# Experts of a language-model tower: the downward products and the scaling of rows placed ahead of the next expert's work, and the spectrum's combination placed behind the first five experts

## The chip, the cores and the metric

One core of a Trainium2 chip runs the whole program; the other cores are idle. The metric is device time in microseconds (us). The time before is 1597.18 us, the median of 3 runs (1595.27 to 1597.63).

## The reference, cut to what matters

The tower embeds 8 x 1024 tokens into 128 channels, applies a linear-attention block with an MLP, then a mixture of experts, then a state-space convolution (S4) and a last small mixture. The change touches the mixture of experts and the work on the S4 spectrum that runs beside it:

```python
logits = x_flat @ Wr                                  # 8192 tokens, 8 experts
probs = jax.nn.softmax(logits, axis=0)
vals, idx = jax.lax.top_k(probs.T, C)                 # 1024 tokens of each expert
selected = x_flat[idx]
h = jax.nn.gelu(jnp.einsum('ecd,edf->ecf', selected, W1) + b1[:, None, :], approximate=False)
out_e = jnp.einsum('ecf,efd->ecd', h, W2) + b2[:, None, :]
weighted = vals[..., None] * out_e
output = jnp.zeros_like(x_flat).at[idx.reshape(-1)].add(weighted.reshape(-1, Dd))
...
k00, k01, k10, k11 = cau(a0 * b0), cau(a0 * b1), cau(a1 * b0), cau(a1 * b1)
at_roots = c_scale[None, :] * (k00 - k01 * k10 / (1.0 + k11))    # the "combination"
K = jnp.fft.ifft(at_roots, n=L, axis=1).real.astype(u.dtype)
```

## The kernel before, in words

The function `moe_experts` handles the eight experts one after the other. Each engine has a program of its own, written out by hand, and semaphores tie them together. For expert e, the steps are:

- **places(e)** (DVE, L1573 to L1587): builds one-hot masks of the chosen tokens from `part16`, `blk16` and two iota tables, all in SBUF.
- **find(e)** (PE, L1675): 64 matmuls turn the masks into a list of 1024 token numbers. **take_list(e)** (DVE, L1591, L1593) copies the list out of PSUM.
- **gather(e)** (POOL, L1558): 8 indirect DMAs fetch the chosen rows of 128 channels and 8 probabilities from DRAM into `sel`, 128 rows each. Two buffers alternate, so gather(e+2) waits until PE has turned `sel` of expert e and until DVE has taken its weights.
- **weights(e)** (DVE, L1598): copies the probabilities out of `sel` into `wt`.
- **turn(e)** (PE, L1683): 8 transposes; ACT copies the result to `selT` (L1650).
- **up(e)** (PE, L1694): 8 products of 512 columns; ACT applies GELU with the bias (L1658) into `hid`.
- **down(e)** (PE, L1703, L1705): 8 groups of four products and one bias product, into `po`, in two halves.
- **y(e)**, the scaling of rows (DVE, L1630): 8 instructions multiply `po` by `wt` into the buffer `y`, in two halves, each of which counts up `s_out`.
- **add(e)** (POOL, `add_rows`, L1485): 8 indirect DMAs add the rows of `y` to `acc` in DRAM. Before the first of them POOL waits until the adds of expert e-1 have landed, since two experts can hold the same token.

PE's order in round e is up(e), find(e+3), turn(e+1), down(e). DVE's is take_list(e+3), places(e+4), some parts of the combination, weights(e+1), y(e). POOL's is gather(e+2), then add(e); it has issued gather(0) and gather(1) ahead of the rounds. SP loads an expert's weights as soon as the down product of the expert two before it is done, and behind the last weights the two tables of waves (L1544) and, once the combination is done, the table of the forward transform (L1546).

The combination (`ssm_combine`) is DVE work that nothing in the experts needs. It has 2 halves of 8 parts each. The table `PARTS` says how many parts DVE does in the round of each expert:

```python
PARTS = (1, 1, 1, 2, 4, 4, 3, 0)
```

Behind the last expert PE computes the spectrum from the waves (`ssm_spectrum`, L2290 to L2293, then L2268), DVE folds it (L2313 to L2255), and ACT and DVE keep it. SP waits until the last adds have landed and reads `acc` back into `H` in four chunks (L1549); DVE takes statistics of each chunk (L1636). This ends the block, and `row_stats` and the convolution begin.

Of the kernel before, what the change touches and what calls it, by code (L numbers as in the profile page):

```python
# [1488 lines left out]
def moe_experts(nc, w, k, rows, acc, rt, y, s_scatter, ssm, HX, LM, fwds, Kt, odd, KA, KB, dc, H, stats, done, outer):  # L1489
# [7 lines left out]
    with ExitStack() as ctx:  # L1497
# [26 lines left out]
        per = NT // CHUNKS  # L1524
        s_H = [m.sem(f"H{c}") for c in range(CHUNKS)]
        acc_v = acc.rearrange("(n p) c -> p n c", p=P)
        PARTS = (1, 1, 1, 2, 4, 4, 3, 0)
        AHEAD = 3
        with nc.Block() as block:
            @block.sync  # L1530
# [41 lines left out]
            def _(dve):  # L1572
# [23 lines left out]
                def weights(e):  # L1596
                    dve.wait_ge(s_gather[e % 2], (e // 2 + 1) * ADDS)
                    nc.vector.tensor_copy(wt[e % 2][:, :], sel[e % 2][:, :, P + e]).then_inc(s_wt, 1)  # L1598
# [10 lines left out]
                st = Steps(dve, m.sem("combine"))  # L1609
                for e in range(EXPERTS):  # L1610
                    u = e % 2
                    if e + AHEAD < EXPERTS:
                        take_list(e + AHEAD)
                    if e + AHEAD + 1 < EXPERTS:
                        places(e + AHEAD + 1)
                    for j in range(PARTS[e]):
                        combine(dve, st, part // 8, part % 8)
                        part += 1

                    if e + 1 < EXPERTS:  # L1620
                        if e:
                            dve.wait_ge(s_out, 2 * e)
                        weights(e + 1)
                    dve.wait_ge(s_wt, e + 1)
                    after(dve, s_scatter[u], ADDS * (e // 2))
                    for h in range(2):
                        dve.wait_ge(s_down, 2 * e + h + 1)
                        for t in range(4):
                            c = 4 * h + t
                            ins = nc.vector.tensor_scalar(y[u][:, c, :], po[h][:, t, :], wt[u][:, c:c + 1], None, ALU.mult)  # L1630
                        ins.then_inc(s_out, 1)

                def chunk_stats(c):
                    dve.wait_ge(s_H[c], 16)
# [31 lines left out]
            def _(pe):  # L1666
# [43 lines left out]
                turn(0)  # L1710
                for e in range(EXPERTS):
                    up(e)
                    if e + AHEAD < EXPERTS:
                        find(e + AHEAD)
                    if e + 1 < EXPERTS:
                        turn(e + 1)
                    down(e)
                spectrum_pe(pe)


# [553 lines left out]
def ssm_spectrum(nc, b, Kt, odd, waves, fwds, KA, KB, dc, m, Y, pc, pd, pz, done):  # L2274
# [7 lines left out]

    def on_pe(pe):
        pe.wait_ge(done["waves"], 32)
        for v in range(2):
            for t in range(4):
                c = slice(P * t, P * t + P)
# [294 lines left out]
```

## Time and profile before

| what | us |
|---|---|
| median of 3 runs | 1597.18 |
| the profiled execution | 1597.01 |
| its span, first to last instruction | 1595.30 |
| busy in the span: PE | 1279.0 |
| busy: DVE | 1026.6 |
| busy: ACT | 659.3 |
| busy: POOL | 379.2 |

The profile is of one execution. Busy times are over the whole span, which has many stages; the experts take from about 934 to 1193 us of it. The span leaves 1.71 us of the execution's time outside. A DMA instruction on POOL counts as busy while POOL works on issuing it; the transfer itself goes on behind it.

### The profile page before, as it was taken

How to read it: one execution, taken by the hardware profiler on the slowest of the kernel's cores; microseconds unless marked ns; L12 is line 12 of the kernel's file. 1: busy time of each engine (PE TensorE's matmuls, PEld its weight loads, DVE VectorE, ACT ScalarE, POOL GpSimd, SP SyncE). 2: the span in 40 equal slices, each digit the busy share in tenths (PEclk: the TensorE clock that was granted, in tenths of full speed). 3: DMA queues.
4: the chain of work that ended last, by engine and by line, in shares of the span. 5: the costliest groups of instructions: out<-in, count | busy, mean ns of one | idle time of the engine just before them, and what ended most of it. 6: DMA issues, size and time to landing. Idle time of an engine off the chain costs nothing. (4 is left out here: it accounts for less than half of the span.)

```text
span 1595.3 us, 26356 instructions
## 1 busy us (share of the span) xinstructions
PE 1279.0 (80%) x9481; PEld 1008.3 (63%) x9481; DVE 1026.6 (64%) x2338; ACT 659.3 (41%) x1235; POOL 379.2 (24%) x260
## 2 busy tenths in 40 slices
PE   4636898899889869997499959985847999948886
PEld 3525676777767647772499948774746888834443
DVE  3836777777777743445899975477155689854453
ACT  1564656656665424433599712312110110014332
POOL 0003312322231200000000047888722223400111
PEclk9968999999999969998555558988878999979998
DMA  3000000000000000113100012335452000000001
GB/s 138 1 15 0 2 2 0 0 0 0 0 0 0 1 14 27 39 40 110 10 0 0 0 46 52 68 52 126 97 117 81 0 1 0 0 0 21 27 26 33
DMA packets 59993, 45.84 MB, mean 29 GB/s; under 512 B 13511, under 2 KB 54426, under 8 KB 58906
## 3 DMA queue, kind: packets, MB, share of 16 engines
q1 hardware_dynamic: 48644, 36.33, 7.4%
q0 software_dynamic: 11264, 8.66, 4.0%
q8 instruction: 40, 0.66, 0.2%
q14 instruction: 23, 0.19, 0.0%
q10 hardware_dynamic: 22, 0.01, 0.0%
HBM read 27.94 MB, written 17.04 MB: 28 GB/s over the span
## 5 line engine op out<-in xcount | busy, mean ns | idle before, releaser
L1558 POOL DMA_INDIRECT ex_sel<-rows,moe_lists x64 | 75.2, 1176 | 422.2 <-DVE moe_lists L1593 403.1
L1346 PE MATMUL banks<-moe_W,all_LM 128*128 (+1 forms) x512 | 117.2, 424 | 13.2 <-DVE all_LM L1443 13.2
L1346 PEld LDWEIGHTS banks<-moe_W,all_LM 128*128 128x128 f32 x512 | 112.3, 332 | 14.6 <-issue 10.8
L1485 POOL DMA_INDIRECT acc<-moe_y,moe_lists x64 | 107.8, 1684 | 31.1 <-issue 18.6
L2387 PE MATMUL banks<-sc_YF,sc_inv 128*128 128x256 f32 x448 | 99.7, 384 | 5.1 <-ACT all_HX L2415 5.1
L2415 ACT COPY all_HX<-banks 128x512 f32<-128x512 f32 x32 | 17.9, 591 | 197.9 <-DVE all_stats L2497 104.6
L2387 PEld LDWEIGHTS banks<-sc_YF,sc_inv 128*128 128x128 f32 x448 | 86.0, 193 | 18.2 <-issue 6.2
L1003 DVE TENSOR_TENSOR at_pm<-banks,at_see 128x768 f32<-128x768 f32 x64 | 58.2, 951 | 52.5 <-PE banks L819 52.5
L651 ACT COPY at_pm<-banks 32x128 f32<-32x128 f32 (+1 forms) x192 | 56.5, 294 | 81.8 <-PE banks L819 79.9
L819 PE MATMUL banks<-at_qc,at_kc 32*128 32x128 f32 x1280 | 74.1, 292 | 13.8 <-ACT at_pm L651 9.2
L819 PEld LDWEIGHTS banks<-at_qc,at_kc 32*128 32x128 f32 x1280 | 60.0, 187 | 33.9 <-ACT at_pm L651 11.7
L1658 ACT ACTIVATE ex_hid<-banks,moe_b 128x512 f32<-128x512 f32 x64 | 44.0, 688 | 82.1 <-PE banks L1694 82.0
L1703 PE MATMUL banks<-ex_W,ex_hid 128*128 128x128 f32 x512 | 74.9, 294 | 0.0
L1703 PEld LDWEIGHTS banks<-ex_W,ex_hid 128*128 128x128 f32 x512 | 70.4, 213 | 0.5 <-issue 0.5
L2424 POOL TENSOR_TENSOR sc_YF<-sc_T 128x256 f32<-128x256 f32 x32 | 30.7, 960 | 161.4 <-DVE sc_T L2454 161.4
L1128 ACT ACTIVATE mlp_hid<-banks 128x512 f32<-128x512 f32 x64 | 38.2, 597 | 67.2 <-PE banks L1145 67.2
L1145 PE MATMUL banks<-mlp_hT,all_W1T 128*128 128x512 f32 x128 | 60.7, 618 | 1.8 <-ACT mlp_hT L1122 1.8
L1916 PE MATMUL banks<-ff_xT,all_fc1T 128*128 128x512 f32 x128 | 60.9, 619 | 0.7 <-ACT ff_xT L1872 0.7
L762 PE MATMUL banks<-all_Wv,at_xvc 128*128 128x128 f32 x320 | 42.3, 297 | 22.9 <-ACT at_v L625 22.9
L1152 PE MATMUL banks<-all_W2T,mlp_hid 128*128 128x128 f32 x512 | 59.6, 275 | 0.0
L1864 POOL TENSOR_TENSOR ff_wide<-ff_ex,all_ones 128x512 f32<-128x512 f32 x16 | 16.7, 1044 | 180.1 <-DVE ff_ex L1830 180.1
L1152 PEld LDWEIGHTS banks<-all_W2T,mlp_hid 128*128 128x128 f32 x512 | 58.4, 192 | 0.5 <-issue 0.5
(513 smaller groups left out, 3163.6 us busy)
## 6 DMA issues: line engine op xcount, KB each, us to landing
tok_tok<-in_x SPq DMA_DIRECT2D x4, 1024.0 KB, 7.8
acc<-all_HX SPq DMA_DIRECT2D x16, 256.0 KB, 2.3
rows<-rl_xn SPq DMA_DIRECT2D x16, 256.0 KB, 2.4
ex_W<-in_L_ffn_W SPq DMA_DIRECT2D x16, 256.0 KB
out<-ff_yo SPq DMA_DIRECT2D x16, 256.0 KB, 2.2
all_LM<-in_c_fwd SPq DMA_DIRECT2D x1, 2816.0 KB, 10.5
sc_inv<-in_c_inv SPq DMA_DIRECT2D x1, 2816.0 KB, 9.9
ex_sel<-rows,moe_lists POOLq DMA_INDIRECT x64
```

Source lines behind the costliest of these rows:

```text
L651: ins = nc.scalar.copy(pm[0][r, :, c], PS[r, 0:HEADS, c])
L819: ins = mm(PS[:, h, P * (l - lo):P * (l - lo) + P], kc[r, l, P * g:P * g + P], qc[r, l, P * g:P * g + P], start=True, stop=True, skip_grou ...
L1003: TT(pm[1][:, h0:h1, :], PS[:, h0:h1, 0:(hi - lo) * P], see[:, P * lo:P * hi].unsqueeze(1).broadcast_to([P, h1 - h0, (hi - lo) * P]), ALU. ...
L1145: nc.tensor.matmul(pf[f][:, :], k["W1T"][:, P * f:P * f + P], hT[u][:, :], start=True, stop=True).then_inc(s_up, 1)
L1152: ins = nc.tensor.matmul(po[u][:, t, :], hid[u][:, f, P * t:P * t + P], k["W2T"][:, f, :], start=(f == 0), stop=(f == 3), skip_group_check ...
L1346: ins = nc.tensor.matmul(ps[u][:, q, :], R[u][:, P * q:P * q + P], W2[:, i * 4 + u, :, :].rearrange("p a b -> p (a b)"), start=True, stop= ...
L1485: nc.gpsimd.indirect_dma_start(acc, bass.IndirectOffsetOnAxis(ap=lists[:, e, c:c + 1], axis=0), y[e % 2][:, c, :], None, compute_op=ALU.ad ...
L1558: nc.gpsimd.indirect_dma_start(sel[e % 2][:, c, :], None, rows, bass.IndirectOffsetOnAxis(ap=lists[:, e, c:c + 1], axis=0)).then_inc(s_gat ...
L1658: nc.scalar.activation(hid[h][:, f, :], pf[j % 3][:, :], ACT.Gelu, bias=b1[:, 4 * e + f:4 * e + f + 1]).then_inc(s_gelu, 1)
L1703: nc.tensor.matmul(po[h][:, t, :], hid[h][:, f, P * t:P * t + P], W2[u][:, f, :], start=(f == 0), stop=False, skip_group_check=True)
L1916: nc.tensor.matmul(pf[e % 2][:, :], k["fc1T"][:, e, :], xT[u][:, :], start=True, stop=True).then_inc(s_fc1, 1)
L2387: ins = nc.tensor.matmul(pz[j % 4][:, W_ * h:W_ * h + W_], inv[:, at[c, h] + mat, :], YF[:, c, src, :], start=(n == 0), stop=(n == 2 * len ...
```

## The change

It has three parts. On PE, down(e) comes directly behind up(e), ahead of find(e+3) and turn(e+1). On DVE, y(e) comes first in the round, ahead of take_list(e+3) and places(e+4), and the parts of the combination come last, behind weights(e+1). The table of parts puts all 16 parts behind the first five experts. One wait is added on PE ahead of the spectrum (for the two halves of the combination). In the changed file y stands at L1618 instead of L1630, and the lines behind it, up to the added wait, have numbers lower by one.

```diff
-        PARTS = (1, 1, 1, 2, 4, 4, 3, 0)
+        PARTS = (2, 3, 3, 4, 4, 0, 0, 0)
...
                 for e in range(EXPERTS):
                     u = e % 2
-                    if e + AHEAD < EXPERTS:
-                        take_list(e + AHEAD)
-                    if e + AHEAD + 1 < EXPERTS:
-                        places(e + AHEAD + 1)
-                    for j in range(PARTS[e]):
-                        combine(dve, st, part // 8, part % 8)
-                        part += 1
-
-                    if e + 1 < EXPERTS:
-                        if e:
-                            dve.wait_ge(s_out, 2 * e)
-                        weights(e + 1)
                     dve.wait_ge(s_wt, e + 1)
                     after(dve, s_scatter[u], ADDS * (e // 2))
                     for h in range(2):
...
                         ins.then_inc(s_out, 1)
+                    if e + AHEAD < EXPERTS:
+                        take_list(e + AHEAD)
+                    if e + AHEAD + 1 < EXPERTS:
+                        places(e + AHEAD + 1)
+                    if e + 1 < EXPERTS:
+                        if e:
+                            dve.wait_ge(s_out, 2 * e)
+                        weights(e + 1)
+                    for j in range(PARTS[e]):
+                        combine(dve, st, part // 8, part % 8)
+                        part += 1
...
                     up(e)
+                    down(e)
                     if e + AHEAD < EXPERTS:
                         find(e + AHEAD)
                     if e + 1 < EXPERTS:
                         turn(e + 1)
-                    down(e)
...
         pe.wait_ge(done["waves"], 32)
+        pe.wait_ge(done["k"], 2)
```

PE in the round of the first expert, in the kernel before. L1694 is up(0), L1675 find(3), L1683 turn(1), and L1703 with L1705 the beginning of down(0):

```order
L1694 MATMUL banks<-ex_selT,ex_W 128x512 x8
L1675 MATMUL banks<-ex_rhs,fin_scr 128x16 x64
L1683 MATMUL banks<-all_ident,ex_sel 128x128 x8
L1703 MATMUL banks<-ex_W,ex_hid 128x128 x4
L1705 MATMUL banks<-ex_b,all_row 128x128
```

The same place in the changed kernel, where L1693 is up(0), L1702 with L1704 the end of down(0), L1674 find(3) and L1682 turn(1):

```order
L1693 MATMUL banks<-ex_selT,ex_W 128x512 x8
...
L1702 MATMUL banks<-ex_W,ex_hid 128x128 x4
L1704 MATMUL banks<-ex_b,all_row 128x128
L1674 MATMUL banks<-ex_rhs,fin_scr 128x16 x64
L1682 MATMUL banks<-all_ident,ex_sel 128x128 x8
L1693 MATMUL banks<-ex_selT,ex_W 128x512 x8
```

Down(0) has moved ahead of 64 matmuls of find(3) and 8 of turn(1), and up(1) now follows turn(1) directly.

DVE in the first round before: take_list(3), places(4) (L1576 to the three L1580), part 0 of the combination (L2185, L2186), weights(1) (L1598), and y(0) (L1630):

```order
L1591 COPY ex_half_id<-banks 128x16
L1593 SCALAR_TENSOR_TENSOR moe_lists<-ex_half_id 128x8
L1576 TENSOR_TENSOR ex_rhs<-moe_iota,moe_blk 128x512
L1580 TENSOR_TENSOR fin_scr<-moe_iota,moe_part 128x2048
L1584 TENSOR_TENSOR ex_rhs<-ex_rhs,moe_ids 128x512
L1587 TENSOR_SCALAR ex_rhs<-ex_rhs,moe_ids 128x512
L1580 TENSOR_TENSOR fin_scr<-moe_iota,moe_part 128x2048 x3
L2185 SCALAR_TENSOR_TENSOR moe_W<-all_HX,moe_tau 128x1024
...
L1598 COPY ex_wt<-ex_sel 128x8
L1630 TENSOR_SCALAR moe_y<-banks,ex_wt 128x128 x8
```

And in the changed kernel, where L1618 is y, first of expert 0 and at the end of expert 1, L2184 and L2185 are part 0 and L2190 to L2193 part 1:

```order
L1618 TENSOR_SCALAR moe_y<-banks,ex_wt 128x128 x8
L1591 COPY ex_half_id<-banks 128x16
L1593 SCALAR_TENSOR_TENSOR moe_lists<-ex_half_id 128x8
L1576 TENSOR_TENSOR ex_rhs<-moe_iota,moe_blk 128x512
...
L1580 TENSOR_TENSOR fin_scr<-moe_iota,moe_part 128x2048 x3
L1598 COPY ex_wt<-ex_sel 128x8
L2184 SCALAR_TENSOR_TENSOR moe_W<-all_HX,moe_tau 128x1024
...
L2190 SCALAR_TENSOR_TENSOR all_LM<-moe_W,moe_tau 128x512
...
L1618 TENSOR_SCALAR moe_y<-banks,ex_wt 128x128 x8
```

y(0) has moved ahead of places(4) and of all parts of the combination; y(1) stands behind parts 0 and 1. POOL's order, gather(e+2) and then add(e), is unchanged.

## Rows read from the trace of the kernel before

**Rows 1.** The page, busy time and share of the span by engine.

```profile
PE 1279.0 (80%) x9481; PEld 1008.3 (63%) x9481; DVE 1026.6 (64%) x2338; ACT 659.3 (41%) x1235; POOL 379.2 (24%) x260
```

**Rows 2.** Timeline of POOL: start us, us, what, [idle before it <- releaser].

```profile
972.43 0.95 POOL L1558 DMA_INDIRECT ex_sel<-rows,moe_lists  x1 [0.30 <-issue]
978.64 1.62 POOL L1485 DMA_INDIRECT acc<-moe_y,moe_lists  x1 [5.26 <-DVE moe_y L1630]
...
1005.59 1.63 POOL L1485 DMA_INDIRECT acc<-moe_y,moe_lists  x1 [0.31 <-issue]
...
1116.67 1.62 POOL L1485 DMA_INDIRECT acc<-moe_y,moe_lists  x1 [0.30 <-issue]
...
1135.91 1.55 POOL L1485 DMA_INDIRECT acc<-moe_y,moe_lists  x1 [4.54 <-DVE moe_y L1630]
...
1153.25 1.55 POOL L1485 DMA_INDIRECT acc<-moe_y,moe_lists  x1 [2.73 <-DMA acc<-moe_y,moe_lists]
```

**Rows 3.** Timelines of SP and of DVE behind the last adds.

```profile
1169.81 11.36 SPq L1549 DMA_DIRECT2D all_HX<-acc  x4
...
1176.60 3.19 DVE L1636 BATCH_NORM_STATS2 all_stats<-all_HX 128x6 f32<-128x128 f32 x16 [10.66 <-DMA all_HX<-acc]
...
1186.90 6.28 DVE L1636 BATCH_NORM_STATS2 all_stats<-all_HX 128x6 f32<-128x128 f32 x32
```

**Rows 4.** Timeline of PE: first three experts' rounds and expert 7's turn.

```profile
952.86 8.40 PE L1694 MATMUL banks<-ex_selT,ex_W 128*128 128x512 f32 x16
961.10 4.20 PE L1675 MATMUL banks<-ex_rhs,fin_scr 128*128 128x16 bf16 x64
...
966.38 1.92 PE L1703 MATMUL banks<-ex_W,ex_hid 128*128 128x128 f32 x8
...
976.62 7.03 PE L1694 MATMUL banks<-ex_selT,ex_W 128*128 128x512 f32 x16
...
999.99 7.03 PE L1694 MATMUL banks<-ex_selT,ex_W 128*128 128x512 f32 x16
...
1122.91 1.97 PE L1683 MATMUL banks<-all_ident,ex_sel 128*128 128x128 f32 x8 [12.28 <-DMA ex_sel<-rows,moe_lists]
```

**Rows 5.** Timeline of DVE in the first two rounds.

```profile
965.63 0.42 DVE L1576 TENSOR_TENSOR ex_rhs<-moe_iota,moe_blk 128x512 bf16<-128x512 bf16 x1
...
971.22 1.28 DVE L2185 SCALAR_TENSOR_TENSOR moe_W<-all_HX,moe_tau 128x1024 f32<-128x1024 f32 x1
...
976.21 2.16 DVE L1630 TENSOR_SCALAR moe_y<-banks,ex_wt 128x128 f32<-128x128 f32 x8
...
993.66 1.15 DVE L2191 SCALAR_TENSOR_TENSOR all_LM<-moe_W,moe_tau 128x512 f32<-128x512 f32 x1
```

**Rows 6.** POOL's two lines: ns min/median/max, first and last start.

```profile
L1485 POOL DMA_INDIRECT acc<-moe_y,moe_lists x64: 1553/1562/3448, 978.6 to 1166.3; - x64
L1558 POOL DMA_INDIRECT ex_sel<-rows,moe_lists x64: 940/966/2242, 934.6 to 1115.4; - x64
```

**Rows 7.** Stretches: length; PE, PEld, DVE, ACT, POOL busy (x instructions); PEclk; DMA share, GB/s.

```profile
934.50:955.80 21.30, 14.01 (x140) 11.73 (x141) 17.63 (x26) 3.14 (x4) 17.98 (x11) 0.51 0.30 80
962.10:973.40 11.30, 11.30 (x111) 11.30 (x110) 8.00 (x11) 1.17 (x2) 9.08 (x8) 0.85 0.20 49
978.60:1131.40 152.80, 123.47 (x850) 100.46 (x849) 89.69 (x173) 39.31 (x59) 126.22 (x88) 0.84 0.44 91
...
1077.90:1090.60 12.70, 4.25 (x10) 1.52 (x8) 12.60 (x22) 4.12 (x6) 10.39 (x8) 0.79 0.26 62
1105.80:1116.50 10.70, 4.83 (x12) 1.84 (x10) 9.50 (x18) 4.53 (x7) 8.43 (x8) 0.97 0.88 289
```

**Rows 8.** Timelines of POOL and DVE, two adds and what DVE did beside one.

```profile
988.02 1.55 POOL L1485 DMA_INDIRECT acc<-moe_y,moe_lists  x1 [0.30 <-issue]
...
1041.17 3.45 POOL L1485 DMA_INDIRECT acc<-moe_y,moe_lists  x1 [0.30 <-issue]
...
1039.35 2.76 DVE L2171 TENSOR_TENSOR all_LM<-all_LM 128x256 f32<-128x256 f32 x8
```

## The prediction

> **What bounds the kernel now.** The page gives POOL only 379.2 us of busy time against PE's 1279.0 [rows 1], so over the whole span POOL looks harmless. The experts are one stage, though, so I read the timeline of each engine there. POOL is the engine that hardly stops: from 978.6 to 1131.4 its 88 DMA instructions (add(0) to add(5), gather(3) to gather(7)) are busy 126.22 of 152.80 us [rows 7], and what is left is the 0.30 us between two neighbours [rows 2]. One expert costs POOL (1116.67 - 978.64) / 5 = 27.6 us [rows 2]. PE's round, from one up to the next, is 23.37 us (976.62 to 999.99) [rows 4], so PE waits for POOL's gathers; the last time for 12.28 us [rows 4].
>
> Only three idle gaps of POOL lie behind its first gather: 5.26 us ahead of add(0), waiting for y(0); 4.54 us ahead of add(6), waiting for y(6); 2.73 us ahead of add(7), waiting for the adds of expert 6 to land [rows 2]. Behind the last add everything is a chain: SP reads acc back from 1169.81, DVE starts its first statistics at 1176.60 and ends the last at 1186.90 + 6.28 = 1193.2 [rows 3]. So what ends POOL's last add earlier ends the stage earlier, one for one.
>
> **The change, part by part.** All is summed against the profiled execution, 1597.01 us (span 1595.30 plus 1.71), which is 0.17 us under the median of the three runs.
>
> *Down ahead of find and turn, y ahead of the masks: expert 0.* up(0) ends at 961.10 and down(0) starts at 966.38, since find(3) (4.20 us) and turn(1) stand between [rows 4]. Now down(0) starts at 961.1. It took 976.62 - 966.38 = 10.24 us, with slow first products (1.92 us for 8 records) [rows 4]; I keep that as the upper price. Then it ends by 971.3, the second half of y(0) takes half of 2.16 us [rows 5], and y(0) is done by 972.4 at the latest. POOL meanwhile issues gather(2). Its 8 instructions were busy 9.08 us [rows 7], against 8 x 0.940 = 7.52 us at the shortest duration of the line [rows 6]; the 1.56 us of stretch came from beside the masks of expert 4 and part 0, which now come later. So gather(2) ends at 973.38 - 1.56 = 971.8 and add(0) starts at 972.1 (after the 0.30 us step) instead of 978.64. **Gain 6.5 us** (5.8 if y(0) is at its late end, 972.4 plus a handover of about 0.4).
>
> *The same at expert 6.* y(6) waited for turn(7), which waited for gather(7) [rows 4]; now down(6) does not stand behind turn(7). But add(6) also has to wait for the adds of expert 5 to land. The price of that is the row of add(7): 2.73 us [rows 2]. add(5) ended at 1135.91 - 4.54 = 1131.37; add(6) can start at 1134.10 and not at 1131.7. **Gain 1.8 us**, and not 4.2. The wait ahead of add(7) stays 2.73 us. down(7) and y(7) are one up, one down and one y behind gather(7), about 7.0 + 10.2 + 2 + 2 us [rows 4, 5], that is some 23 us behind the end of gather(7); add(7) comes two adds (2 x 15 us) and two waits behind it, so it is not held.
>
> *DVE work laid beside POOL.* This is the term that speaks against the change. POOL's instructions get longer while DVE works. From 978.6 to 1131.4 the 48 adds and 40 gathers would take 48 x 1.553 + 40 x 0.940 = 112.1 us at their shortest [rows 6] and took 126.22: 14.1 us of stretch for 89.69 us of DVE work, 0.157 us per us [rows 7]. The same rate in other stretches: 0.43 in the first gathers (17.98 for 11 instructions, DVE 17.63), 0.195 in gather(2), 0.23 in gather(6), 0.10 in gather(7) [rows 7]. Behind the change, masks 4 (971.22 - 965.63 = 5.6 us) and part 0 (to 976.1, 4.9 us) [rows 5] move from beside gather(2) and POOL's gap to beside the adds, so the busy POOL has 100.2 us of DVE beside it. At 0.10 the stretch is 10.0 us (4.1 less than now), at 0.23 it is 23.0 us (9 more). I take 0.17, a little above the long stretch's mean, because masks 5 to 7 now fall beside gathers more than adds and masks beside gathers had the highest rate: 17.0 us. **Loss 2.9 us.**
>
> Not every DVE instruction does this: an add beside masks took 1.55 us, no longer than alone, another beside the products of line 2171 took 3.45 [rows 8]. The Trainium skill (SBUF — State Buffer, Who interferes with whom) says that a DVE instruction with two SBUF inputs contends with a GpSimd instruction that reads SBUF; its section on the two sides of SBUF calls the shared port pair an exclusive lock, where the loser blocks for the whole instruction. The trace agrees on who contends and not on the price, which is 0.16 of the overlap here and not up to 1. By the page's price the 10.5 us newly laid beside POOL would cost up to 10.5 us, and the sum would be 1599.2.
>
> *PE's new order otherwise.* turn(e+1) is now followed at once by up(e+1), which needs ACT's copies; up(0) stood in the same way and started at 952.86 without a gap shown [rows 4]. The slow products move from the head of down to the head of up: up(0) took 8.40 against 7.03 us [rows 4]. PE's round stays at 22 to 24 us against POOL's 27.6: costed at nothing, hidden by POOL. find(e+3) moves behind down(e) by some 9 us; its list is wanted only by gather(e+3), a round later.
>
> *Combination between y(e) and y(e+1).* y(1) now stands behind masks 4, part 0 and part 1 (four instructions of 1.15 us [rows 5], 4.3 us back to back). find(3) ends at about 975.5, so DVE is through at about 990.5. down(1) ends by 975.5 + 2.0 + 8.4 + 10.2 = 996.1 and y(1) by 997.4; add(1) is due at 1005.59 - 6.5 = 999.1 at the earliest. Cover of 1.7 us at the worst, growing by 4 us a round. The fullest round (expert 3: masks, parts 0 to 3) has 5.6 + 4.9 + 2 x 4.3 + 5 at most + 2.2 = 26.3 us, under POOL's 27.6. Nothing.
>
> *SP's tables and the added wait.* The waves and the transform table go out earlier, behind the weights of expert 7. They lay beside gather(7) (DMA share 0.88), where POOL's stretch was the lowest of all, 0.10 [rows 7], so I cost the move at nothing. Bounds: 0.9 us either way, gather(7)'s whole stretch (8.43 - 7.52). The wait of PE for the combination is met long before PE arrives, since the last part ends with DVE's round of expert 4. Behind POOL's end the tail is the same chain.
>
> Sum: 1597.01 - 6.5 - 1.8 + 2.9 = **1591.6 us**, a gain of 5.4. 0.2% is 3.2 us, about what a measurement of this kernel can tell from no change.
>
> **The rivals.**
> - *The stretch falls* (rate 0.10, as beside gather(7)): for it, the adds seem to bear DVE better than the gathers. 1597.0 - 8.3 - 4.1 = 1584.6.
> - *The stretch rises to 0.23*, as beside gather(6): for it, the parts are packed into experts 0 to 4 and the masks slide beside gathers; against it, the total of DVE's work is nearly the same. 1597.0 - 8.3 + 9 = 1597.7: no change. A full block by the 10.5 us newly laid there gives the same verdict (-8.3 + 10.5).
> - *Slower: POOL's DMA issue loses to DVE at the rate of the first gathers.* Place: add(0) to add(5). Price: 0.43 x 100.2 = 43 us of stretch, 29 more than now, 1597.0 + 29 - 8.3 = 1617.7. It decides from a rate of 0.22 (the 8.3 us are eaten); by 0.2% from 0.26. For it, masks alone did this at 934 to 956; against it, all later stretches, with masks in them, are at 0.23 or less.
> - *y(e) comes late* because DVE is busy with parts or PE's round grows beyond 27.6 us: each us over the cover of 1.7 us at y(1) is lost once. By 5 us it gives 1596.7, and only by 12 is it slower by 0.2%.
> - *The gap ahead of add(0) is not y(0)'s alone*: then only expert 6's part is gained, 1595.2 without the loss. The row names DVE's y as the releaser, so I give it little.
>
> **How the numbers follow.** Forecast 0.60; stretch falls 0.15 (also faster); stretch 0.23 or full block 0.15 (no change); slower by the high rate 0.06; late y or another releaser 0.04 (mostly no change). That makes faster 0.75, within 0.2% 0.18, slower 0.07. The range cuts the ends: rates of 0.125 (12.5 us, 1587.1) and 0.22 (22.0 us, 1596.6), so 1587.0 to 1596.8.
>
> **What would show it.** Right: add(0) starts near 972 with 0.30 us of idle ahead of it, add(6) starts with about 2.7 us behind a landing and not behind y, POOL's stretch from add(0) to add(5) is near 17 us, the statistics end near 1188. Wrong: a wait of POOL for y at expert 1 or later, a stretch beyond 22 us between add(0) and add(5), or a tail that no longer starts from POOL's last landing.

## The result, and the profile after

| | before | changed |
|---|---|---|
| median of 5 runs, us | 1595.36 (1594.93 to 1597.63) | 1586.03 (1584.93 to 1590.48) |
| profiled execution, us | 1597.01 | 1585.76 |
| its span, us | 1595.3 | 1584.0 |

The ratio is 0.9943, with a 95% interval of 0.9928 to 0.9958: 9 us faster, within 6.7 to 11.5. The prediction had the sign and the place, and its gain of 5.4 us was too small; the measured time lies 1 us below its range. Part of that last 1 us is scatter of the starting point: the prediction started from 1597.01 us, and the kernel before has a median of 1595.36 here.

The page of the changed kernel: busy time by engine, and among the DMA issues the table of the forward transform (KB each, us from issue to landing). The work is the same as in [rows 1]; the table took 15.6 us to land, in the kernel before 10.5.

```profile
PE 1280.4 (81%) x9481; PEld 1002.9 (63%) x9481; DVE 1026.4 (65%) x2338; ACT 659.0 (42%) x1235; POOL 377.7 (24%) x260
...
all_LM<-in_c_fwd SPq DMA_DIRECT2D x1, 2816.0 KB, 15.6
```

POOL's timeline, the rows that answer to [rows 2] (start us, us, what, idle before it and its releaser):

```profile
969.77 0.94 POOL L1558 DMA_INDIRECT ex_sel<-rows,moe_lists  x1 [0.30 <-issue]
971.02 1.63 POOL L1485 DMA_INDIRECT acc<-moe_y,moe_lists  x1 [0.30 <-issue]
...
1109.92 1.62 POOL L1485 DMA_INDIRECT acc<-moe_y,moe_lists  x1 [1.29 <-DMA acc<-moe_y,moe_lists]
...
1127.13 1.56 POOL L1485 DMA_INDIRECT acc<-moe_y,moe_lists  x1 [2.50 <-DMA acc<-moe_y,moe_lists]
...
1144.18 1.66 POOL L1485 DMA_INDIRECT acc<-moe_y,moe_lists  x1 [2.44 <-DMA acc<-moe_y,moe_lists]
```

The gap of 5.26 us ahead of add(0) is gone, the wait ahead of add(6) is for a landing and no longer for y, and there is one wait that was not there before: 1.29 us ahead of add(5), at 1109.92, until the adds of expert 4 had landed.

PE in the first two rounds, against [rows 4]. Down(0) starts where up(0) ends, at 959.86, and find(3) and turn(1) come behind it. Down(0) takes 8.9 us (959.86 to 968.79), not the 10.24 us kept for it; up(1) takes the slow products, 8.85 us.

```profile
951.58 8.45 PE L1693 MATMUL banks<-ex_selT,ex_W 128*128 128x512 f32 x16
959.86 1.05 PE L1702 MATMUL banks<-ex_W,ex_hid 128*128 128x128 f32 x8
...
968.79 4.20 PE L1674 MATMUL banks<-ex_rhs,fin_scr 128*128 128x16 bf16 x64
972.84 1.95 PE L1682 MATMUL banks<-all_ident,ex_sel 128*128 128x128 f32 x8
974.65 8.85 PE L1693 MATMUL banks<-ex_selT,ex_W 128*128 128x512 f32 x16
```

DVE's timeline, y(0) and the second half of y(1), against [rows 5]. y(0) is complete at 970.1, before gather(2) ends at 970.71, so add(0) waits for nothing. y(1) is complete at 993.6, and add(1) starts at 999.51.

```profile
964.60 1.13 DVE L1618 TENSOR_SCALAR moe_y<-banks,ex_wt 128x128 f32<-128x128 f32 x4 [10.88 <-PE banks L1704]
968.99 1.13 DVE L1618 TENSOR_SCALAR moe_y<-banks,ex_wt 128x128 f32<-128x128 f32 x4 [3.26 <-PE banks L1704]
...
992.47 1.13 DVE L1618 TENSOR_SCALAR moe_y<-banks,ex_wt 128x128 f32<-128x128 f32 x4 [3.08 <-PE banks L1704]
```

The stretch from add(0) to add(5), against the third line of [rows 7]: POOL busy 126.10 us, with 101.36 us of DVE beside it instead of 89.69.

```profile
970.90:1124.70 153.80, 147.34 (x973) 112.04 (x973) 101.36 (x191) 47.89 (x71) 126.10 (x88) 0.87 0.43 91
```

SP and DVE behind the last add, against [rows 3]. SP is busy for 9.83 us with issuing its four transfers of acc (11.36 before); the transfers go on behind that, and the last lands 17.3 us after SP began (18.7 before). The second 16 statistics wait 0.42 us for their chunk (1.74 before, in a row of DVE that [rows 3] leaves out):

```profile
1181.53 3.19 DVE L1636 BATCH_NORM_STATS2 all_stats<-all_HX 128x6 f32<-128x128 f32 x16 [1.74 <-DMA all_HX<-acc]
```

The changed kernel, SP and then DVE:

```profile
1093.07 0.43 SPq L1546 DMA_DIRECT2D all_LM<-in_c_fwd  x1
...
1160.64 9.83 SPq L1549 DMA_DIRECT2D all_HX<-acc  x4
```

```profile
1167.19 3.19 DVE L1635 BATCH_NORM_STATS2 all_stats<-all_HX 128x6 f32<-128x128 f32 x16 [21.77 <-DMA all_HX<-acc]
1170.80 3.19 DVE L1635 BATCH_NORM_STATS2 all_stats<-all_HX 128x6 f32<-128x128 f32 x16 [0.42 <-DMA all_HX<-acc]
...
1176.17 6.28 DVE L1635 BATCH_NORM_STATS2 all_stats<-all_HX 128x6 f32<-128x128 f32 x32
```

Now the account. I measure from the start of POOL's first gather (934.58 before, 933.39 in the changed kernel), because what lies ahead of it is the same program and its 1.2 us of difference is scatter. The end is that of the last statistics, 1193.18 and 1182.45. I call this length the stage; it is 258.60 us before and 249.06 us in the changed kernel.

| stretch | before | changed | gained | forecast |
|---|---|---|---|---|
| first gather to add(0) | 44.06 | 37.63 | 6.4 | 6.5 |
| add(0) to end of add(5) | 152.73 | 153.60 | -0.9 | -2.9 |
| wait ahead of add(6) | 4.54 | 2.50 | 2.0 | 1.8 |
| add(6) to end of add(7) | 31.99 | 31.76 | 0.2 | 0 |
| end of add(7) to last statistics | 25.28 | 23.56 | 1.7 | 0 |
| stage | 258.60 | 249.06 | 9.5 | 5.4 |

The rest of the 11.3 us between the two spans is the 1.2 us ahead of the stage and 0.6 us behind it. The stages behind the experts differ by up to 5 us between executions of unchanged code (402 or 407 us to the end in the profiles below), so the stage is a sharper measure than the run, and I give both.

### The profile page after: what moved, and what is told of

Read it like the earlier page. It is cut to its first block and busy times, and to the rows that moved or that the text cites. A ratio compares the mean times of both kernels' runs of the same rounds, so it can differ in the third digit from the quotient of the medians.

```text
span 1584.0 us, 26360 instructions
## 1 busy us (share of the span) xinstructions
PE 1280.4 (81%) x9481; PEld 1002.9 (63%) x9481; DVE 1026.4 (65%) x2338; ACT 659.0 (42%) x1235; POOL 377.7 (24%) x260
## 5 line engine op out<-in xcount | busy, mean ns | idle before, releaser
L1346 PEld LDWEIGHTS banks<-moe_W,all_LM 128*128 128x128 f32 x512 | 112.3, 331 | 14.6 <-issue 10.8
L819 PEld LDWEIGHTS banks<-at_qc,at_kc 32*128 32x128 f32 x1280 | 60.0, 187 | 33.9 <-ACT at_pm L651 11.7
L1693 PE MATMUL banks<-ex_selT,ex_W 128*128 128x512 f32 x128 | 69.0, 700 | 0.3 <-issue 0.3
L1702 PE MATMUL banks<-ex_W,ex_hid 128*128 128x128 f32 x512 | 67.6, 275 | 0.0
L1702 PEld LDWEIGHTS banks<-ex_W,ex_hid 128*128 128x128 f32 x512 | 62.9, 192 | 3.8 <-issue 3.8
L1649 ACT COPY ex_selT<-banks 128x512 f32<-128x512 f32 x16 | 9.3, 586 | 126.7 <-PE banks L1682 126.7
## 6 DMA issues: line engine op xcount, KB each, us to landing
all_LM<-in_c_fwd SPq DMA_DIRECT2D x1, 2816.0 KB, 15.6
```

The costliest lines, as they stand in the source:

```text
L819: ins = mm(PS[:, h, P * (l - lo):P * (l - lo) + P], kc[r, l, P * g:P * g + P], qc[r, l, P * g:P * g + P], start=True, stop=True, skip_grou ...
L1346: ins = nc.tensor.matmul(ps[u][:, q, :], R[u][:, P * q:P * q + P], W2[:, i * 4 + u, :, :].rearrange("p a b -> p (a b)"), start=True, stop= ...
L1693: nc.tensor.matmul(pf[j % 3][:, :], W1[u][:, P * f:P * f + P], selT[h][:, :], start=True, stop=True).then_inc(s_up, 1)
L1702: nc.tensor.matmul(po[h][:, t, :], hid[h][:, f, P * t:P * t + P], W2[u][:, f, :], start=(f == 0), stop=False, skip_group_check=True)
```

## The experiments

"Stage" is the length defined above; 258.60 is before, 249.06 the changed kernel. "Stretch" is what POOL's 48 adds and 40 gathers from add(0) to add(5) took beyond their shortest, 112.1 us. Some expectations put the changed kernel's stretch at 13.1 us; by this sum it is 126.10 - 112.1 = 14.0.

**1. PE's order alone** (down(e) ahead of find and turn, with the added wait):

```diff
                     up(e)
+                    down(e)
...
-                    down(e)
```

> Only PE's order is changed (down directly behind up). Theory A (POOL's idle gaps ahead of add(0) and add(6) are the gain, and y(0) needs both orders): find(3) now ends about 973 instead of 965, and DVE still does take_list(3), the masks and part 0 (10.5 us) ahead of y(0), so add(0) starts some 8 to 10 us later than before, while add(6) waits about 2.5 us for a landing instead of 4.5 us for y: 6 to 8 us slower than before. Rival B (PE's order alone carries the gain): 6 to 9 us faster.

Measured: 1606.31 us, ratio 1.0064 (1.0047 to 1.0081), stage 267.59. POOL's timeline shows the price at add(0):

```profile
986.00 1.62 POOL L1485 DMA_INDIRECT acc<-moe_y,moe_lists  x1 [15.64 <-DVE moe_y L1630]
```

DVE's round still begins with take_list(3), whose find(3) now stands behind down(0); masks and part 0 follow, and y(0) comes last. PE's half of the change makes y later, not earlier.

**2. DVE's order alone** (y(e) first, parts last, old `PARTS`, old order of PE; the added wait is in):

```diff
-                    if e + AHEAD < EXPERTS:
-                        take_list(e + AHEAD)
...
                     dve.wait_ge(s_wt, e + 1)
...
                         ins.then_inc(s_out, 1)
+                    if e + AHEAD < EXPERTS:
+                        take_list(e + AHEAD)
...
+                    for j in range(PARTS[e]):
+                        combine(dve, st, part // 8, part % 8)
```

> Only DVE's order is changed (y first, parts of the combination last), with the old table of parts and PE's old order. Theory A: y(0) still waits for down(0) behind find(3) and turn(1), so add(0) starts within 1 us of where it did, gap about 5 us or more (gather(2) is no longer stretched), and add(6) keeps its gap of 4.5 us: within 2 us of before. Rival B (DVE's order alone carries the gain): 5 us faster or more.

Measured: 1607.87 us, ratio 1.0063 (1.0047 to 1.008), stage 267.39. Nearly no change had been expected, so this missed. POOL's timeline and the stretch from add(0) to add(5):

```profile
976.27 1.84 POOL L1485 DMA_INDIRECT acc<-moe_y,moe_lists  x1 [6.36 <-DVE moe_y L1618]
...
1160.50 1.55 POOL L1485 DMA_INDIRECT acc<-moe_y,moe_lists  x1 [4.92 <-DMA acc<-moe_y,moe_lists]
```

```profile
976.20:1137.60 161.40, 127.35 (x882) 102.88 (x881) 91.21 (x173) 40.31 (x62) 134.75 (x88) 0.86 0.39 70
```

add(0) comes no earlier, since down(0) is still behind find(3) and turn(1). What costs is POOL's stretch: 134.75 - 112.1 = 22.6 us where the kernel before has 14.1, with nearly the same DVE work beside it. Its gather(3) alone was stretched by 5.7 us beside 11.6 us of DVE. The two halves of the change each cost 9 us of the stage, and together they cost nothing (the next experiment), so neither can be judged by itself.

**3. Both orders, old table of parts** (the change without its first line):

```diff
-        PARTS = (2, 3, 3, 4, 4, 0, 0, 0)
+        PARTS = (1, 1, 1, 2, 4, 4, 3, 0)
```

> The whole change, except that the table of parts is the old one (1, 1, 1, 2, 4, 4, 3, 0). Theory A: both gaps close as with the whole change, stretch of POOL from add(0) to add(5) within 2 us of 13.1: the time is that of the change within 2 us, 7 to 11 us faster than before. Rival C (packing the combination behind five experts lowers the stretch and carries 3 us or more of the gain): 3 us or more slower than the change.

Measured: 1596.2 us, ratio 0.999 (0.9972 to 1.0008), stage 258.91. The expectation of 7 to 11 us was refuted: without the new table of parts the whole gain is gone, though add(0) starts as early as in the change. Timelines of POOL and of SP, and the stretch from add(0) to add(5):

```profile
1136.62 1.55 POOL L1485 DMA_INDIRECT acc<-moe_y,moe_lists  x1 [8.55 <-DMA acc<-moe_y,moe_lists]
```

```profile
1124.80 0.33 SPq L1546 DMA_DIRECT2D all_LM<-in_c_fwd  x1
```

```profile
971.20:1128.10 156.90, 147.74 (x976) 112.32 (x976) 101.72 (x191) 47.89 (x71) 130.26 (x88) 0.86 0.42 76
```

Two costs are seen. The stretch is 130.26 - 112.1 = 18.2 us against 14.0. And add(6) waits 8.55 us for the adds of expert 5 to land. Those were issued up to 1128.07; the table of the forward transform went out at 1124.80 and took 10.6 us, to 1135.4, and add(6) started at 1136.62. SP may issue that table once the combination is done, and the old parts end in the round of expert 6.

**4. The table of parts alone:**

```diff
-        PARTS = (1, 1, 1, 2, 4, 4, 3, 0)
+        PARTS = (2, 3, 3, 4, 4, 0, 0, 0)
```

> Only the table of parts is changed, in the old orders. Theory A: two parts instead of one stand ahead of y(0), so add(0) starts 4.3 us later, and the gap ahead of add(6) is kept: 3 to 5 us slower than before. Rival C (the packing gains by a lower stretch): stretch between add(0) and add(5) 3 us lower or more, and the time no slower than before.

Measured: 1600.99 us, ratio 1.0021 (1.0008 to 1.0035), stage 261.86. add(0) waits 8.43 us for y(0), which now stands behind part 1 too, and add(6) 5.78 us. The stretch from add(0) to add(5):

```profile
981.60:1131.90 150.30, 119.00 (x830) 98.47 (x829) 84.50 (x166) 35.59 (x54) 123.62 (x88) 0.81 0.45 90
```

It is 123.62 - 112.1 = 11.5 us for 84.50 us of DVE, 0.136 per us: in the old orders too, the new table of parts has the lower rate.

**5. More DVE work with two SBUF inputs beside POOL** (three parts of the second half done twice, into the same places):

```diff
-                        combine(dve, st, part // 8, part % 8)
+                        for n in range(2 if 8 <= part < 11 else 1):
+                            combine(dve, st, part // 8, part % 8)
```

> The changed kernel, but DVE does parts 0, 1 and 2 of the second half twice: 13.5 us more of instructions with two inputs in SBUF, beside gather(5), add(3) and perhaps gather(6). Theory D (the stretch goes with two-input DVE work, 0.14 us per us on average, and y has a cover of about 14 us at add(4)): 1 to 3 us more stretch on POOL than with the change, no wait for y. Rival E (each such us stops POOL for its length): 8 us more or more.

Measured: 1592.68 us, ratio 0.9961 (0.9943 to 0.9979), stage 254.03, 5.0 more than the change.

```profile
971.40:1129.80 158.40, 148.60 (x963) 112.14 (x963) 115.37 (x203) 47.79 (x71) 128.36 (x88) 0.87 0.44 89
```

```profile
1115.09 1.62 POOL L1485 DMA_INDIRECT acc<-moe_y,moe_lists  x1 [3.75 <-DMA acc<-moe_y,moe_lists]
```

14.0 us more of DVE give 128.36 - 126.10 = 2.3 us more of stretch, 0.16 per us, the mean rate of [rows 7]. The other half is again the wait for a landing: the table went out at 1099.10, and landed at 1114.1 after 15.0 us, and add(5) waited 3.75 us, to 1115.09.

**6. More DVE work with one SBUF input** (15 reciprocals in the same places, into a spare tile):

```diff
+        junk = m.sb("junk", [P, P])
...
+                        if 8 <= part < 11:
+                            for n in range(5):
+                                st.link(nc.vector.reciprocal(junk[:, :], k["ones"][:, :]))
```

> The changed kernel, but behind each of the parts 0, 1 and 2 of the second half DVE does 5 reciprocals of 128 columns on a spare tile, some 13 us in all with one SBUF input. Theory D (one-input instructions do not stretch POOL): stretch within 0.5 us of the change's 13.1. Rival F (any DVE work stretches POOL at the mean rate, as the prediction summed it): 2 us more.

Measured: 1591.01 us, ratio 0.9951 (0.9935 to 0.9967), stage 250.27, 1.2 more than the change.

```profile
971.10:1125.50 154.40, 144.23 (x934) 109.24 (x934) 116.35 (x206) 44.61 (x68) 125.49 (x88) 0.86 0.44 92
```

15.0 us more of DVE and no more stretch (125.49 against 126.10). The pair of experiments 5 and 6 differs in more than the number of inputs: a reciprocal takes about 0.95 us for 128 columns, so it also reads far less per us than a part does, and no run parts the two. The 1.2 us come from elsewhere: add(4) waited 2.52 us for y(4), which stood behind the added work, and the wait of 1.29 us ahead of add(5) is gone. The tables of waves left at 1098.59 and the forward table at 1100.00, so only the last add of expert 4, issued at 1098.74, was caught. It landed after 10.8 us, at 1109.6, and POOL was issuing gather(7) until 1110.40.

**7. Both tables held until gather(7) has landed:**

```diff
                 sp.wait_ge(s_oused, CH * EXPERTS)
+                sp.wait_ge(s_turned, 2 * EXPERTS)
```

> The changed kernel, but SP waits until PE has turned expert 7's rows before it sends the two tables of waves and the table of the transform. Theory G (the tables' transfer, now beside add(4), delays the landing of add(4) and makes POOL wait 1.29 us ahead of add(5)): the wait there falls to 0.30 us, about 1 us less to the start of add(5). Rival: the landing is late for another reason and the wait stays.

Measured: 1590.03 us, ratio 0.9958 (0.9945 to 0.9972), stage 252.03, 3.0 more than the change. Timelines of POOL and of SP:

```profile
1131.05 1.56 POOL L1485 DMA_INDIRECT acc<-moe_y,moe_lists  x1 [6.26 <-DMA acc<-moe_y,moe_lists]
```

```profile
1114.30 0.43 SPq L1547 DMA_DIRECT2D all_LM<-in_c_fwd  x1
```

The wait ahead of add(5) is gone, as expected of the tables as its cause, and the wait ahead of add(6) has grown from 2.50 to 6.26 us: the table landed after 14.4 us at 1128.7, and add(6) started at 1131.05. The wait goes where the table goes.

**8. All parts behind the last expert** (one execution; here the combination is no longer beside POOL's DMAs):

```diff
-        PARTS = (2, 3, 3, 4, 4, 0, 0, 0)
+        PARTS = (0, 0, 0, 0, 0, 0, 0, 16)
```

> The changed kernel, but all 16 parts of the combination come behind expert 7, so that DVE does only masks, weights and y beside POOL up to add(5). The end of the stage will be later, since PE waits for the combination there; what counts is POOL from add(0) to add(5). Theory D: DVE beside it falls from 101 to about 38 us and the stretch from 13.1 to 4 to 6 us; if the parts stretch POOL at the mean rate. Rival H (masks carry most of the stretch, as in the first gathers): 8 us or more are left.

Measured: 1639.58 us; the combination now lies behind everything. Only the stretch from add(0) to add(5) is of interest:

```profile
972.30:1118.50 146.20, 144.83 (x991) 111.20 (x991) 38.91 (x93) 47.66 (x71) 119.53 (x88) 0.91 0.43 77
```

119.53 - 112.1 = 7.4 us of stretch for 38.91 us of masks and y, 0.19 per us, between the two expectations. The parts then account for 14.0 - 7.4 = 6.6 us in the change, for 101.36 - 38.91 = 62.5 us of DVE: 0.11 per us.

**9. The old table of parts, and the transform's table held until the adds of expert 5 have landed** (experiment 3 with one wait more):

```diff
                 sp.wait_ge(done["k"], 2)
+                sp.wait_ge(s_scatter[1], ADDS * (EXPERTS // 2 - 1))
                 sp.dma_start(fwds, w["c_fwd"]).then_inc(done["fwd"], 16)
```

> The whole change with the old table of parts, as in the third experiment, but SP sends the 2.8 MB table of the transform only when the adds of expert 5 have landed. Theory I (adds that are issued while this table is in flight land only with it; there the table left at 1124.8, in the middle of add(5), and POOL waited 8.55 us ahead of add(6)): the wait falls to 2.5 us and the time by 5 to 6 us, to about 6 us faster than before; what then still parts it from the full change is 3 to 4 us of stretch. Rival J (the old table of parts is slow for DVE's and POOL's work alone): the wait stays above 6 us, or the time within 2 us of the third experiment's.

Measured: 1592.18 us, ratio 0.997 (0.9954 to 0.9987), stage 252.31. Timelines of POOL and of SP:

```profile
1131.70 1.55 POOL L1485 DMA_INDIRECT acc<-moe_y,moe_lists  x1 [2.52 <-DMA acc<-moe_y,moe_lists]
```

```profile
1131.02 0.33 SPq L1547 DMA_DIRECT2D all_LM<-in_c_fwd  x1
```

One DMA issued 6.2 us later took the wait ahead of add(6) from 8.55 to 2.52 us and 6.6 us off the stage. What still separates it from the change, 3.25 us, is the stretch of the old parts, less the 1.0 us that the change waits ahead of add(5): POOL's busy time from add(0) to add(5) is 130.34 us, 4.2 more than in the change.

**10. Both tables ahead of expert 7's weights** (the change with SP's block of tables moved forward):

```diff
+                    if e == EXPERTS - 1:
+                        sp.wait_ge(s_oused, CH * EXPERTS)
+                        for s, n in enumerate(("kcos", "ksin")):
+                            sp.dma_start(waves[:, s, :, :], w["c_" + n]).then_inc(done["waves"], 16)
+                        sp.wait_ge(done["k"], 2)
+                        sp.dma_start(fwds, w["c_fwd"]).then_inc(done["fwd"], 16)
                     after(sp, s_down, 2 * e - 2)
... (the same lines are taken out behind the loop)
```

> The changed kernel, but SP sends the waves and the transform table ahead of the weights of expert 7 instead of behind them. Theory I: the table now leaves when the combination ends (about 1085), at the first add of expert 4 instead of its fifth, and has landed by 1100, so the wait ahead of add(5) falls from 1.29 to 0.30 us, and nothing else changes: about 1 us faster than the change. Rival: the weights of expert 7 come too late and up(7) or add(7) waits: slower than the change.

Measured: 1586.82 us, ratio 0.9924 (0.9903 to 0.9944), stage 248.47. The table leaves at 1086.41 and lands after 10.3 us, while expert 4's adds are being issued, and no wait ahead of add(5) is left (0.30 us). It is the shortest stage of the kernels with this order of statistics, by 0.6 us; the runs can't tell its time from the change's.

**11. The forward transform held back on PE until the last adds have landed** (one execution):

```diff
+        done["last"] = (s_scatter[1], ADDS * EXPERTS // 2)
...
         pe.wait_ge(done["fwd"], 16)
+        pe.wait_ge(*done["last"])
```

> The changed kernel, but PE begins the forward products of the spectrum only when the last adds have landed, so that they run beside the reading back of acc, as they did before the change. Theory K (PE's forward products beside the reading back slow it): SP's four DMAs take 11 us or more instead of 9.83, and the second chunk's statistics wait over 1 us instead of 0.42. Rival L (the difference of 1.5 us came from something else): 9.8 us and 0.42 us as with the change. The keeping of the spectrum gets later by some 3 us either way.

Measured: 1589.57 us. This asked whether reading acc back was slow before because PE's forward products ran beside it. They ran beside it here (1161.31 to 1176.5), and SP's issuing was still quick:

```profile
1161.29 9.81 SPq L1550 DMA_DIRECT2D all_HX<-acc  x4
```

SP's time of issuing is not the whole transfer, though. By the landings in the trace the four chunks came 6.5, 10.1, 15.2 and 18.7 us after SP began; in the changed kernel it was 6.5, 10.1, 13.7 and 17.3, in the kernel before 6.8, 11.7, 15.3 and 18.7. So here the same delay of about 1.5 us fell on the third chunk instead of the second, where the statistics don't show it. The view of the DMAs from 1173 to 1175 us has one packet there that is not of acc:

```profile
q8 instruction: 1, 0.02, 3.8%
```

**12. The kernel before with the added wait alone, and the kernel before once more** (one execution each, on the same chip):

```diff
         pe.wait_ge(done["waves"], 32)
+        pe.wait_ge(done["k"], 2)
```

> The kernel before, with the one added wait of PE for the combination. Rival N (the added wait, which the slow readings of acc lack and all quick ones have, is behind it): SP's four DMAs take about 9.8 us and the second chunk's statistics wait 0.42 us. Theory O (it is not the wait): 10.9 us or more and 1.4 us or more, as in the kernel before.

> The kernel before, unchanged, profiled once more. If the slow reading of acc belongs to the kernel, SP's four DMAs take about 11.4 us again and the second chunk's statistics wait 1.7 us; if it differs from execution to execution, 9.8 us and 0.42 us can be seen here too.

Measured: 1597.71 and 1594.81 us. SP's issuing takes 11.02 and 11.04 us, and the second statistics wait 1.62 and 1.61 us. So the slow reading back belongs to the kernel before and not to one execution, and the added wait has no part in it. The second kernel also shows how well the waits ahead of adds repeat: 5.28, 4.67 and 3.05 us against 5.26, 4.54 and 2.73 of [rows 2].

**13. Six of gather(7)'s eight DMAs between add(4) and add(5), two ahead of add(6)** (experiment 10, with the adds waiting for y by halves, and the last statistics ahead of the keeping of the spectrum):

```diff
...
-                        gather(e + 2)
+                        gather(e + 2, 0, NBLK - 2 if e + 3 == EXPERTS else NBLK)
+                    if e + 2 == EXPERTS:
+                        gather(e + 1, NBLK - 2)
...
```

> Tables early, and besides: the last two DMAs of gather(7) are issued between add(5) and add(6), inside the wait for the landing; an add begins on the first half of y; and DVE keeps the spectrum behind the statistics of the last chunk. If POOL's chain alone sets the end, add(7) ends 2.2 us earlier than with the tables early, and the whole is 3 us faster than the change. Rival M (expert 7 becomes the bound: turn(7), up(7), down(7) and y(7) come behind the late gather): add(7) waits for y and the gain is lost or turned.

Measured: 1591.57 us, ratio 0.9949 (0.9932 to 0.9966). It filled the wait of 2.5 us ahead of add(6) with the two gathers, and gave it back at once ahead of add(7), which now waits for y(7):

```profile
1143.91 1.55 POOL L1487 DMA_INDIRECT acc<-moe_y,moe_lists  x1 [4.30 <-DVE moe_y L1622]
```

The stage has its statistics in another order here; to ACT's load of its table behind it, it is 250.19 us against 249.33 of the change. Nothing is gained; experiment 10, from which it starts, took 1586.82 us.

## Why the prediction was right or wrong

**What bounds the kernel: right.** POOL sets the end of the stage. Every wait or stretch put on it in experiments 1 to 7 came out at the end, nearly one for one; in experiment 3, for instance, 6.5 us gained ahead of add(0) and 1.5 in the tail stand against 4.1 more from add(0) to add(5) and 4.0 more of wait ahead of add(6), and the stage is as long as before.

**add(0) 6.5 us earlier: right, 6.4.** Down(0) and y(0) ended earlier still than the working had them, and hid behind gather(2). The text took PE's and DVE's orders as one step, and experiments 1 and 2 show that they are: alone, each costs 9 us of the stage.

**The wait ahead of add(6) becomes that for a landing, 1.8 us: right, 2.0,** but only on a condition that the prediction did not see (below).

**"DVE work laid beside POOL", a loss of 2.9 us: the step that failed by the most, mis-sized by 3.0.** The stretch was to grow from 14.1 to 17.0 us and stayed at 14.0. DVE's time beside the busy POOL did grow as counted (101.4 us, worked out as 100.2). The rate fell, from 0.157 to 0.138 per us. The rule that one rate holds is what failed. The same orders with the old parts give 18.2 us for 101.7 (0.18), DVE's order alone 22.6 for 91.2 (0.25), masks and y alone 7.4 for 38.9 (0.19), and the change's parts 0.11 for the rest. The table of parts alone has 0.136 (experiment 4), as the change has, while the kernel before and experiments 1 to 3, all with the old table, have 0.157 to 0.25: the lower rate goes with the new table. That masks fall beside gathers, which led me to go above the mean, was true of them; but the parts cost less than the mean. Which instruction of POOL meets which one of DVE decides, by an amount that the runs give and don't explain. The rival that the stretch falls, 10.0 us, was no better: the truth lies between. Its time, 1584.6 us, lies nearer the measured 1586.03 than the forecast does, and that is luck, since the tail's 1.7 us and the starting point are in it.

The row of [rows 8] where an add stood unharmed is no example of one input: the masks beside it (L1580, from 988.40) read two tiles in SBUF, so the prediction's sentence that the trace agrees on who contends was more than this row shows. Nor do masks spare everything. In the changed kernel the 8 gathers that overlap masks and almost nothing else take 0.74 us more than the shortest on average, and the 16 that overlap 0.7 us or more of other DVE work and no masks 0.06. Experiments 5 and 6 give the better comparison: 14.0 us more of instructions with two SBUF inputs gave 2.3 us of stretch, 15.0 us of instructions with one gave none. The Trainium skill (SBUF — State Buffer, Who interferes with whom) says that a DVE instruction with two SBUF inputs contends with a GpSimd instruction that reads SBUF, and the runs agree, though they don't part the number of inputs from the amount read. Of the price, its rule is that the loser is blocked for the whole instruction; experiment 5 shows 0.16 of the added time, and the sum by that rule, 1599.2 us, is off by 13.

**"SP's tables... I cost the move at nothing": the step that failed in kind.** The row behind it, the high DMA share beside gather(7), spoke of how fast POOL issues, and the cost is not there. It is in when the adds land. In the profiles of this table an add that is issued while the table of 2.8 MB is under way lands only about when the table does:

| kernel | table issued, landed | next add starts | its wait |
|---|---|---|---|
| changed | 1093.1, 1108.7 | add(5) 1109.92 | 1.29 |
| experiment 5 | 1099.1, 1114.1 | add(5) 1115.09 | 3.75 |
| experiment 7 | 1114.3, 1128.7 | add(6) 1131.05 | 6.26 |
| experiment 3 | 1124.8, 1135.4 | add(6) 1136.62 | 8.55 |
| experiment 2 | 1147.5, 1158.2 | add(7) 1160.50 | 4.92 |
| experiment 6 | 1100.0, 1115.2 | add(5) 1110.70, one add caught, landed 1109.6 | covered by gather(7) |
| experiment 9 | 1131.0, 1141.7 | add(6) 1131.70, expert 5's adds landed before the table left | 2.52 |
| before | 1115.5, 1126.0 | add(6) 1135.91, add(5) issued until 1131.37 | covered |

The view of POOL's adds in the changed kernel by their line, with the landing times of the 64 (us, min, median and max), has the same: 3.3 us at the median, and 13.0 us at the most; all four adds issued from 1091.4 to 1097.0 took 8 us or more.

```profile
L1485 POOL DMA_INDIRECT acc<-moe_y,moe_lists x64: 1554/1573/2506, 971.0 to 1157.3; - x64
...
DMA to landing us min/median/max: 3.2/3.3/13.0
```

All of the wait is hidden when POOL has something else to issue until the table has landed, as gather(7) has in the change up to 1108.62. So the table of parts, which the prediction counted as a cost alone, is what carries the gain: it ends the combination early enough that the forward table leaves beside add(4) and gather(7), where its landing costs 1.0 us, and not beside add(5) with nothing behind it, where it costs 6. With it the stage is 249.06 us and without it 258.91; of these 9.9 us the stray landing is 6.6 (experiment 9) and the stretch most of the rest.

What holds the adds can be read from the packets. The DMAs of the changed kernel from 1100 to 1103 us, with the forward table (hardware_dynamic) and the indirect DMAs (software_dynamic) both under way:

```profile
q1 hardware_dynamic: 48, 1.08, 84.9%
q0 software_dynamic: 48, 0.02, 5.8%
```

The two queues have the same number of packets, one for one. But a packet of the table is 1.08 MB / 48 = 22.5 KB and keeps a DMA engine for 0.85 us, and a packet of an add is 512 B and takes 0.06 us. In experiment 3 from 1130 to 1133 us it is 56 to 53, in experiment 7 from 1120 to 1124 us, where the last of the waves stand ahead of the table, 102 to 101. The table has 128 such packets and an add of 128 rows has 128 small ones, 8 each for every engine. So, as an estimate from these numbers, the packets of one add need 8 x 0.91 = 7.3 us beside the table, where an add alone lands 3.3 us after its issue; by then the table has had its 8 turns too, and a second add behind the first gets through only when the table is done. The Trainium skill (DMA: Bandwidth & Descriptors, Queues, rings and completion order) says that each DMA engine takes turns between the queues it has work for, packet by packet, and the trace agrees: the turns are fair by packets and not by bytes.

**"Behind POOL's end the tail is the same chain": wrong by 1.7 us.** The chain is the same, but the second chunk of acc lands 10.1 us after SP began and not 11.7, so DVE ends earlier. It is late in the kernel before (twice), with the added wait, and with the table of parts alone, at 11.2 to 11.7 us; it comes after 10.0 to 10.2 us in the change and in every other kernel but that of experiment 8, where SP issues the forward table directly ahead of acc. The added wait is not the cause (experiment 12). The kernel before, its DMAs from 1177 to 1180 us:

```profile
q1 hardware_dynamic: 434, 0.86, 102.6%
q8 instruction: 1, 0.02, 2.5%
```

One packet of 16 KB of instructions starts at 1178.43 and keeps one DMA engine for 1.2 us, while the chunk needs all 16. The four profiles with a late second chunk all have this packet between the landings of the first chunk and the second, 8.1 to 8.6 us after SP began. In experiments 11 and 13 it comes 12.6 to 12.8 us after, and the third chunk or the fourth is late instead. In the others, experiment 8 aside, it comes before SP begins. In all 16 profiles such a packet starts while PE is at its forward products: these ended before SP began in the change (1159.9 against 1160.6), and ran beside the reading in the kernel before (1166.1 to 1180.9). So the suspicion behind experiment 11 was near the mark. No run moved the packet alone, so that it is the cause rests on these profiles, and whose instructions it holds is not shown.

Sum by the measured terms: 6.4 + 2.0 + 0.2 + 1.7, less 0.9, which is 1.0 of new wait ahead of add(5) and a stretch 0.1 smaller, makes 9.5 us before rounding; the forecast was 5.4. Of the 4.1 us between, 3.0 is the stretch, 1.7 the tail, 0.4 small gains on either side of add(6), and 1.0 goes the other way, SP's tables.

## What to carry to other kernels

Where an engine waits for its own DMAs to land, look for the big load on another queue that shares the DMA engines, compare the sizes of the packets and not only the bytes, and move that one issue: in experiment 9 it was worth 6.6 us with nothing else changed. An edit of orders on two engines is one step, so cost it and test it as one, and ask of a table that balances work not only what its work lies beside but what its end sets free. A mean rate of contention is good for a bound and not for a term.

## What the runs showed of the hardware

- Indirect adds into DRAM issued while a direct load of 2.8 MB was under way landed only about with it: one took 13.0 us instead of 3.3, and POOL waited up to 8.55 us. The DMA engines served the two queues one packet for one (48 to 48 in 3 us), 22.5 KB in 0.85 us against 512 B in 0.06 us. The load itself took 10.3 to 10.7 us alone and 14.4 to 15.6 us right behind the tables of waves on the same queue.
- Issuing an indirect DMA took POOL 0.94 us (gather) or 1.55 us (add) undisturbed, with 0.30 us between two. Beside DVE work that is mostly instructions with two SBUF inputs it took more, 0.11 to 0.25 us per us of DVE as a mean over whole stretches and 0.5 in one gather; beside 15 reciprocals with one input, no more.
- The same four transfers of acc landed their second chunk 10.0 to 10.2 us after SP began in some kernels and 11.2 to 11.7 us in others, repeatably. The late ones all have one packet of 16 KB of instructions, 1.2 us on one DMA engine, inside that chunk.
- PE ran down(0) in 8.9 us directly behind up(0), and in 10.2 us behind find and turn [rows 4]; the slow products moved to up(1), 8.85 us against 7.03.
